# Two PSUM banks for the edge sums of a graph layer, and one bank for the two products of a tile

### Which function is being tuned?

```python
xn = layernorm(x)
# graph part, two layers: gather source rows, weight them, sum by target node
h = elu(segment_sum((xn @ W1)[src] * w[:, None], dst) + b1)
h = elu(segment_sum((h  @ W2)[src] * w[:, None], dst) + b2)
# mixing part, per tile of 128 nodes: linear attention, then an MLP
Q, K = elu(xn @ Wq) + 1, elu(xn @ Wk) + 1
KV   = einsum('shd,shv->hdv', K, (xn @ Wv) / L)
msg  = layernorm(attention(Q, KV) @ Wm, g1, b1)                    # first product
msg  = layernorm(relu(concat([xn, msg]) @ W1m) @ W2m, g2, b2)      # second product
x    = x + h + (xn + msg)
# then a routed mixture of 8 experts on layernorm(x), added to x
```

### What was edited?

`sums` becomes two tiles in two PSUM banks, chosen by the parity `u` of the turn, and TensorE's first edge product waits for the add of two turns before instead of one. The bank for it comes from the second stage's `row_ps`: its two halves of 256 columns now share one bank, and TensorE waits, ahead of the message product L984, until VectorE has normalised the MLP's output of the tile before out of that bank (the first of the two `scaled_ready` counts of a tile, set by L1038 through L1020).

```diff
-        sums = ps("sums", TURN * KD, WIN).rearrange("p (g k) w -> p g k w", g=TURN)
+        sums = [ps(f"sums{u}_", TURN * KD, WIN).rearrange("p (g k) w -> p g k w", g=TURN) for u in range(2)]
...
-                    last = nc.tensor.matmul(sums[:, g, h, :], rows[:, u, k, h * P:(h + 1) * P], sel[:, u, k, :],
+                    last = nc.tensor.matmul(sums[u][:, g, h, :], rows[:, u, k, h * P:(h + 1) * P], sel[:, u, k, :],
                                             start=(c == 0), stop=(c == GROUP - 1))
...
-        def add_window(g, at):
+        def add_window(g, u, at):
             window = m.agg[:, :, bass.ds(at, WIN)]
-            return nc.vector.tensor_tensor(window, window, sums[:, g, :, :], ALU.add)
+            return nc.vector.tensor_tensor(window, window, sums[u][:, g, :, :], ALU.add)
...
-                        add_window(g, low[g]).then_inc(added, 1)
+                        add_window(g, u, low[g]).then_inc(added, 1)
...
-                                add_window(g, at).then_inc(further_step, 1)
+                                add_window(g, u, at).then_inc(further_step, 1)
...
                     mix.pe(pe, i, u, 0)
-                    if not before_first(i, u, 1):
-                        wait_apart(pe, turn_added, t, m.pe_passed)
+                    if not before_first(i, u, 2):
+                        wait_apart(pe, turn_added, t - 1, m.pe_passed)
                     wait_apart(pe, sel_ready, t + 1, m.pe_passed)
...
-    row_ps = [ps(f"row_ps{n}_", 1, D)[:, 0, :] for n in range(2)]
+    row_ps = [of[:, 0, :] for of in shared("row_ps", (1, D), (1, D))]
...
             if has_tile(i, u, 1):
                 turn_tile(pe, t + 1, 1 - u, i + u)
+            if not before_first(i, u, 1):
+                wait_apart(pe, scaled_ready, 2 * t - 1, m.pe_passed)
             pe.wait_ge(msg_t_ready, t + 1)
             for k in range(KD):
                 last = nc.tensor.matmul(row_ps[0], msg_t[:, k, :], m.w_m[:, k, :], start=(k == 0), stop=(k == KD - 1))
```

### What did one profiled run look like?

The page is one execution under the profiler, slowest core; times in us unless marked ns, Lnnn a source line. Parts: engine busy times, 40 slices in busy tenths (PEclk is TensorE's granted clock), DMA queues, the critical chain, the costliest instruction groups (busy, mean ns, idle before and its releaser), DMA issues. The chain is left out here.

```text
span 5095.7 us, 87621 instructions
## 1 busy us (share of the span) xinstructions
PE 4157.0 (82%) x24996; PEld 3776.0 (74%) x24997; DVE 2615.5 (51%) x9389; ACT 868.3 (17%) x2619; POOL 3479.2 (68%) x3768
## 2 busy tenths in 40 slices
PE   0677777777777777769888899898888998689998
PEld 0567677677677676758888888888888888568887
DVE  7433333333333333336666666666666675544444
ACT  2100000010001000011222222222222221241111
POOL 0677777777777777767777777777777777235554
PEclk9767767777777777659999999999999998599999
DMA  7444443433433443334455555544554545322222
GB/s 213 144 116 118 119 118 117 118 118 117 119 118 117 119 118 118 115 100 120 139 153 148 148 147 151 149 145 147 151 149 144 148 147 153 99 73 73 73 73 70
DMA packets 360922, 639.48 MB, mean 125 GB/s; under 512 B 105293, under 2 KB 230093, under 8 KB 360701
## 3 DMA queue, kind: packets, MB, share of 16 engines
q0 software_dynamic: 171840, 469.16, 32.0%
q1 hardware_dynamic: 181333, 155.10, 9.7%
q10 hardware_dynamic: 7632, 13.77, 0.7%
HBM read 548.72 MB, written 89.00 MB: 125 GB/s over the span
## 5 line engine op out<-in xcount | busy, mean ns | idle before, releaser
L405 PEld LDWEIGHTS sums<-sel,rows 128*128 128x128 f32 x13312 | 1941.9, 228 | 730.3 <-DMA rows<-xn,idx 387.1
L405 PE MATMUL sums<-sel,rows 128*128 128x64 f32 x13312 | 1964.8, 312 | 604.4 <-DVEq L524 315.3
L458 POOL DMA_INDIRECT rows<-h,idx x1632 | 1557.5, 954 | 516.5 <-issue 504.3
L458 POOL DMA_INDIRECT rows<-xn,idx x1632 | 1549.8, 950 | 497.1 <-issue 497.1
L413 DVE TENSOR_SCALAR sel<-cols,rel_now,wgt_now 128x64 f32<-128x64 f32 x3360 | 778.4, 335 | 7.8
L419 DVE TENSOR_TENSOR agg<-agg,sums 128x128 f32 x832 | 240.1, 289 | 837.5 <-issue 408.9
L622 DVE TENSOR_TENSOR pre<-z,b_g 128x256 f32<-128x256 f32 x98 | 41.6, 424 | 550.4 <-PE z L617 550.4
L1826 PE MATMUL e_hidden_ps<-tokens_t,w 128*128 128x256 f32 x1248 | 278.1, 381 | 0.9 <-ACT tokens_t L1850 0.9
L1838 PE MATMUL y_ps<-w,e_hidden 128*128 128x256 f32 x1248 | 277.5, 381 | 0.0
L997 PE MATMUL hidden_ps<-xt,w 128*128 128x128 f32 x1568 | 252.5, 284 | 15.7 <-ACT msg_t L1118 15.4
L1826 PEld LDWEIGHTS e_hidden_ps<-tokens_t,w 128*128 128x128 f32 x1248 | 238.6, 191 | 34.1 <-ACT tokens_t L1850 1.3
(11 more groups left out here) (230 smaller groups left out, 4772.6 us busy)
## 6 DMA issues: line engine op xcount, KB each, us to landing
rows<-xn,idx POOLq DMA_INDIRECT x1632
rows<-h,idx POOLq DMA_INDIRECT x1632
w<-in_ffn_w SPq DMA_DIRECT2D x16, 1024.0 KB, 7.8
ln_rows<-in_x SPq DMA_DIRECT2D x52, 256.0 KB
xn<-ln_normed ACTq DMA_DIRECT2D x52, 256.0 KB, 4.3
kv_tile<-xn SPq DMA_DIRECT2D x98, 128.0 KB, 2.1
h<-h_rows SPq DMA_DIRECT2D x98, 128.0 KB, 1.9
tile<-xn SPq DMA_DIRECT2D x98, 128.0 KB
```

Source lines behind the costliest of these rows:

```text
L405: last = nc.tensor.matmul(sums[:, g, h, :], rows[:, u, k, h * P:(h + 1) * P], sel[:, u, k, :], start=(c == 0), stop=(c == GROUP - 1))
L458: nc.gpsimd.indirect_dma_start(out=rows[:, u, k, :], out_offset=None, in_=source, in_offset=bass.IndirectOffsetOnAxis(ap=of[:, u, k:k + 1] ...
```

### What were the times without the change?

| quantity | value |
|---|---|
| time, median of 3 | 5094.68 us (5094.46 to 5095.78) |
| profiled execution, own time | 5097.45 us |
| its span in the profile | 5095.7 us |
| busy: TensorE (PE) | 4157.0 us, 82% |
| busy: GpSimd (POOL) | 3479.2 us, 68% |
| busy: VectorE (DVE) | 2615.5 us, 51% |
| busy: ScalarE (ACT) | 868.3 us, 17% |
| edge products, L405 | 13312 matmuls, 1964.8 us |
| gathers, L458 | 1632 DMAs in each stage, 1549.8 and 1557.5 us |

### What was predicted before the run?

The prediction took GpSimd to set the first stage and VectorE the second. The wait's 117 us, less about 10 us given back, plus about 5 us for the clock, made +112 us: 5207 us, range 5165 to 5265 us.

### What happened to the run time?

The edit cost 6.6% of the run time.

| | before | after |
|---|---|---|
| time, median | 5095.23 us (5088.16 to 5098.38, 6 runs) | 5434.85 us (5417.81 to 5439.93, 6 runs) |
| ratio after/before | | 1.066 (95% interval 1.0648 to 1.0673) |
| first tile of the second stage to its last (starts of VectorE's q_min) | 1983.7 us | 2320.8 us |
| mean turn there, over 84 turns (from the 11th tile on) | 20.48 us | 24.32 us |
| granted clock, 3000 to 3900 us | 0.96 | 0.81 |

The kernel is 340 us slower. Nearly all of it lies in the second graph stage: 2320.8 - 1983.7 = 337.1 us. The first stage ends where it did: the first tile of the second stage is reached at 2264.88 us, against 2265.11 before.

What follows compares the result with a forecast made beforehand.

Steps and rivals of the forecast that it cites:

- the path of the wait: Second stage: TensorE's added wait delays the dense product z, so VectorE's turn grows 1.3 us; 90 turns, 117 us.
- the clock's term: Second stage: about 5 us more should TensorE's longer idle time lower its granted clock in some turns.
- the first stage stays as it is: First stage: GpSimd's gathers never wait for a semaphore, so a turn lasts 20.0 us whatever TensorE does.
- taking away the wait for the adds: Second stage: an earlier TensorE gives back only VectorE's small wait for it, some 10 us over 90 turns.
- no later slack absorbs it: Rival: slack behind L1233, in register loads and the wait for sums, absorbs the delay; 5068 us; faster by over 0.2%, 0.06.

### Why the prediction missed: the path of the wait was right, the clock's term was not

The main cause of the measured 340 us is the wait that TensorE does ahead of the message product, because two halves that were in two banks now share one. Put into the old kernel alone, with no other part of the change, it gave 5476 us, against 5097 us for the kernel before in the same series. The cost has two parts. With TensorE kept busy up to that wait, by repeating 16 of a turn's 32 edge products, the changed kernel took 5197 us at a granted clock of 1.00. So about 102 us (5197 - 5095) is the wait itself, and about 238 us (5435 - 5197) is TensorE's clock, which stands at 0.81 in the changed kernel's second stage and at 0.96 in the old one's. The split is an estimate: that kernel also carries the repeated work, and its clock is above the old kernel's too.

Point by point:

- **That the first stage stays as it is: right.** GpSimd issues a gather every 1.25 us (718 in 900 us) without waiting for another engine, before and after, and the first tile of the second stage comes at 2264.9 us against 2265.1.
- **That taking away the wait for the adds gives back about 10 us: right in being small, wrong in sign by itself.** VectorE sets the turn, and TensorE ahead of it only waits elsewhere. With the two banks of sums alone the kernel took 5113 us, 0.36% more than before.
- **That the added wait lengthens VectorE's turn by 1.3 us through the dense product: right, for a turn at full clock.** From the end of the normalisation to the take of z it was 3.23 us before and is 4.56 us in such a turn. VectorE spends 0.37 us of it waiting for the message product, which the forecast did not name, and 0.76 us waiting for z. With 12 and 16 products repeated ahead of the wait, a turn at full clock measured 21.42 and 21.53 us, where about 21.6 was forecast.
- **That no later slack absorbs it: right.** It did not come back in the register loads ahead of the adds: VectorE stands 3.4 us there in the old kernel's turn and 3.3 us in the changed one's.
- **"about 5 us more should TensorE's longer idle time lower its granted clock in some turns": this is the step that failed.** The prediction gave the clock 5 us without working it out from any row. The wait leaves TensorE idle for 2.1 to 3.6 us in every turn, and in 28 of the 37 turns from 3000 to 3900 us the clock is then at half somewhere between the wait and z. Where it is low all the way, the message product takes 2.05 us instead of 1.10, a group of 8 edge products takes 3.52 us instead of 1.89, and since these stand between the wait and z, VectorE gets z 5.3 us late instead of 1.3. Measured against the turn of the kernel with 16 repeated products, the clock made 2.8 of the 3.8 us by which the mean turn grew (24.32 - 21.53, of 24.32 - 20.48). The term was about 238 us, not 5, and it alone carried the time past the top of the range, 5265 us.

The evidence for a large term was in the profile before. In its first stage, where TensorE waits for rows, the clock row reads 6 and 7 and not 9; TensorE was 78% busy there, at a mean clock of 0.71. And its second stage had three turns in which the clock was low between the message product and z. One of them, with its windows and one of the first stage:

```profile
3356.33 2.07 PE L984 MATMUL row_ps<-w_m,msg_t 128*128 128x256 f32 x4 [0.92 <-ACT msg_t L1109]
...
3364.73 0.42 DVE L1233 TENSOR_TENSOR pre<-z_xf,b_g 128x256 f32<-128x256 f32 x1 [2.72 <-PE z_xf L1228]
```

```profile
3356.00:3370.00 14.00, 13.67 (x57) 0.51 0.58 172
1000.00:1900.00 900.00, 700.02 (x3685) 0.71 0.40 118
```

That turn took 23.07 us against the mean of 20.48. In all of some 90 turns this would come to 90 x 2.6 = 234 us (an estimate from that one turn), close to the 238 that the clock cost.

The Trainium skill, TensorE: Matmul & The Clock Gate, section "What's actually happening", names two states of the clock, 1.2 and 2.4 GHz. The trace agrees: windows read 0.50 and 1.00. The same page, section "HAM oscillation — how this bites in real kernels", tells of a kernel in which a wait in every pass of a loop throttles the clock anew each time. The changed kernel shows that pattern: the low clock begins in the idle time in front of the message product or up to 1.8 us after it, in 28 of 37 turns.

On why the wait was added at all, the Trainium skill, PSUM — Partial Sum Buffer, section "PSUM bank collisions raise a hardware error", says that two engines must not touch one bank in the same partitions at once, even at different addresses. No run here took the wait away with the two halves in one bank, so no run shows it. With another pair sharing a bank, the transposed message and the message product, whose uses already followed one another, no wait was needed.

What stays open: what about the idle time makes the clock fall. With 1.2 us left ahead of the message product (8 products repeated) the clock was 0.86, with 0.6 us (12 repeated) 0.90, with at most 0.1 us (16 repeated) 1.00. But with the wait and the message product moved behind the third group of edges TensorE idled 1.5 us there and the clock was 0.92; the kernel before idled about 1.2 us ahead of its edge products in each turn and held 0.96; and with 12 repeated products a stretch of 14 turns stayed at full clock that later turns of the same program did not. The place of the idle time, or how the turn lies in time, matters too, and the runs do not tell these apart. Nor do they tell whether the repeated products help by filling that wait or by giving TensorE more work in the turn; no run put them at another place.

### What carries over to other kernels?

When a bank of PSUM is needed, share it between two tiles whose uses already follow one another. A pair that needs a new wait pays for the whole chain from the wait to whatever the engine that sets the turn takes next from TensorE; where such a wait can't be avoided, put TensorE's own work in front of it and keep the awaited products short behind it (here 272 of 340 us came back).

When a change adds idle time to a busy TensorE, price everything behind the wait at both clock levels before summing. Look in the old profile for single turns or other stages that already ran at the low clock: they give the price, here 2.6 us a turn.

Double buffering is worth only what the engine that sets the turn was waiting; here a wait taken off another engine just moved to its next dependence.

### What did the runs show of the hardware that was not expected?

- More work can be faster: repeating 16 of a turn's 32 edge products in front of a wait took the second stage's clock from 0.81 to 1.00 and the kernel from 5435 to 5197 us.
- Filling helps by steps, not in proportion: 8, 12 and 16 repeated products gave 52, 99 and 238 us. The last four products were worth more than the first twelve.
- One program can run at two speeds in one execution: with 12 repeated products, 14 turns of 21.42 us at full clock, later mostly turns of 25.1 and 22.7 us in alternation.
- Where the clock is low matters as much as how often: with the wait and the message product moved, the clock still stood at 0.92, below the old kernel's 0.96, but VectorE never waited more than 0.4 us for z, and the kernel took 5163 us.
